# Unpadded first pointwise convolution in 24 tiles, with its padding made by the second quantisation

**Profiler page.** The page is one execution under the profiler, slowest core; times in us unless marked ns, Lnnn a source line. Parts: engine busy times, 40 slices in busy tenths (PEclk is TensorE's granted clock), DMA queues, the critical chain, the costliest instruction groups (busy, mean ns, idle before and its releaser), DMA issues.

```text
span 378.1 us, 7786 instructions
## 1 busy us (share of the span) xinstructions
PE 364.6 (96%) x2887; PEld 269.9 (71%) x2891; DVE 283.1 (75%) x521; ACT 234.6 (62%) x380; POOL 13.5 (4%) x17
## 2 busy tenths in 40 slices
PE   8989999999999999999999999999999898999986
PEld 7868877887697869787986979697785453455533
DVE  4847687847956893789389568936997799677986
ACT  5436849645953774386459537743965997277871
POOL 6000000020030001000000000000000000000000
PEclk9989999999999999999999999999999999999999
DMA  7846335224432533362244324133400000000005
GB/s 233 230 91 185 82 83 168 53 52 109 131 90 49 119 101 76 78 160 59 50 114 134 90 49 120 39 77 85 99 2 2 0 0 3 0 4 2 2 30 194
DMA packets 19678, 30.67 MB, mean 81 GB/s; under 512 B 4544, under 2 KB 11840, under 8 KB 19648
## 3 DMA queue, kind: packets, MB, share of 16 engines
q1 hardware_dynamic: 19008, 29.35, 29.5%
q10 hardware_dynamic: 640, 0.92, 1.1%
HBM read 10.86 MB, written 2.10 MB: 34 GB/s over the span
## 4 chain that ended last, share of the span: by engine, by line
PE 80%; DVE 7%; ACT 6%; DMA 3%; issue 2%; SPq 1%; DVEq 0%; ACTq 0%
PE sums_ps L778 27%; PE mix_ps L880 13%; PE ps L1396 9%; PE mix_ps L909 6%; PE sums_ps L836 5%; PE mix_ps L836 5%; PE mix_ps L884 4%; DMA D<-D 3%; PE ps L1448 3%; ACT q_I L1089 2%; ACT q_I L1091 2%; PE mix_ps L778 2%; PE mix_ps L918 2%; PE mix_ps L820 1%; DVE part L510 1%
## 5 line engine op out<-in xcount | busy, mean ns | idle before, releaser
L778 PE MATMUL sums_ps<-D,w_hl 128*128 128x480 f32 (+1 forms) x504 | 118.1, 388 | 1.1 <-DMA D<-D 1.1
L778 PEld LDWEIGHTS sums_ps<-D,w_hl 128*128 128x128 f32 x504 | 93.3, 188 | 27.1 <-issue 5.9
L880 PE MATMUL mix_ps<-mix_hl,F_hl 128*128 128x288 f32 x360 | 64.4, 296 | 0.4 <-ACT Y L402 0.4
L402 ACT ACTIVATE Y<-mix_ps 128x288 f32<-128x288 f32 x120 | 48.9, 410 | 21.6 <-PE mix_ps L884 9.7
L880 PEld LDWEIGHTS mix_ps<-mix_hl,F_hl 128*128 128x128 f32 x360 | 55.3, 190 | 2.3 <-ACT Y L402 1.1
L340 ACT ACTIVATE r<-sums_ps,bias_sb 64x512 f32<-64x512 f32 x28 | 19.1, 682 | 42.1 <-PE sums_ps L778 41.9
L510 DVE TENSOR_TENSOR part<-mix_ps,part 64x512 f32<-64x512 f32 x16 | 11.1, 693 | 37.0 <-PE mix_ps L836 36.7
L884 PE MATMUL mix_ps<-mix_hl,X 96*128 96x288 f32 x120 | 35.2, 298 | 0.0
L1396 PE MATMUL ps<-q_q,diag 64*64 64x512 bf16 x576 | 33.4, 389 | 0.1
L360 ACT ACTIVATE D<-part 64x512 fp32r<-64x512 f32 x16 | 10.7, 669 | 31.6 <-DVE part L516 31.6
L1097 ACT ACTIVATE q_I<-ps,w_bias 128x1024 f32 x20 | 21.2, 1110 | 14.5 <-PE ps L1396 14.5
(11 more groups left out here) (143 smaller groups left out, 509.2 us busy)
## 6 DMA issues: line engine op xcount, KB each, us to landing
D<-D SPq DMA_DIRECT2D x88, 112.0 KB, 2.3
x_own<-in_x_pads SPq DMA_DIRECT2D x16, 256.0 KB, 3.4
F<-r SPq DMA_DIRECT2D x64, 64.0 KB, 2.0
F<-in_x_mix SPq DMA_DIRECT2D x16, 128.0 KB, 2.5
F<-part SPq DMA_DIRECT2D x32, 64.0 KB, 2.0
xb<-in_x_res SPq DMA_DIRECT2D x8, 256.0 KB, 2.8
out<-q_res SPq DMA_DIRECT2D x7, 256.0 KB, 2.0
w_raw<-in_w_conv SPq DMA_DIRECT2D x6, 192.0 KB, 3.8
```

Source lines behind the costliest of these rows:

```text
L402: nc.scalar.activation(Y[:, u, g], banks(p, u)[:, g % 4, 0:MIX], ACT.Copy).then_inc(y_out, 1)
L778: last = nc.tensor.matmul(tap_out(conv_sums(s, u)[:, bank, :], d), w_hl[:, wp, n, d, :], tap_in(D[f][u][:, xp], d), start=start and d == 1 ...
L880: nc.tensor.matmul(y, F_hl[u][:, xp, h, k], mix_hl[:, wp], start=n == 0, stop=False, skip_group_check=True)
```

**Old kernel.**

| what | before |
|---|---|
| median of 3 runs | 379.82 us |
| profiled execution | 379.89 us, span 378.1 us |
| granted TensorE clock, mean | 0.995 of full speed |
| TensorE matmuls busy | 364.6 us (96%) |
| VectorE busy | 283.1 us (75%) |
| ScalarE busy | 234.6 us (62%) |
| GpSimd busy | 13.5 us (4%) |

**Reference program.**

```python
def _fake_quant(x, bits):
    qmax = 2.0 ** (bits - 1) - 1.0
    scale = jnp.maximum(jnp.max(jnp.abs(x)) / qmax, 1e-08)
    y = x / scale
    yq = jnp.clip(y + jax.lax.stop_gradient(jnp.round(y) - y), -qmax - 1.0, qmax)
    return yq * scale
...
def _qconv(x, w, stride=1, padding=0, groups=1):
    return _conv(_fake_quant(x, A_BIT), _fake_quant(w, W_BIT), stride=stride, padding=padding, groups=groups)
...
x = _L0_conv_ref(x, ...)          # the dense block
...
out = jax.nn.relu(_qconv(x, w1))
out = jax.nn.relu(_qconv(out, w2, stride=1, padding=1, groups=PLANES))
out = _qconv(out, w3)
return out + x
```

**Modification.** The first pointwise convolution works on the 16x16 values without their pad: 24 tiles of 1024 columns, two matmuls of 512 each; ScalarE evicts 18 and VectorE 6. `fields` has no pad. In partitions of odd row parity an image's rows are kept turned by one, the last row first. The second quantisation writes rows of 16 into fields of 17 in `q2`: an inner pass over 15 rows of each image, and two edge passes, which write the first stored row both into the first and into the last row of the field, each with a scale multiplied by a parity of the partition, so that one of the two becomes the pad row. The depthwise matmuls read the field at a flat offset, with one pad column between two rows. GpSimd writes the pad columns of `q2` once, at the end of the dense part, and no longer zeroes `fields` at the start. The copies of the last images are taken in steps of two, one and one. TensorE has one more filler matmul in the chain of maxima, which is one fold longer.

```diff
...
 FIELD = FS * FS
-CUT = 386
-SLOT = 3 * CUT
-assert SLOT >= BATCH * FIELD
+IMAGES = NB * BATCH
+WIDE = (IMAGES * FS + 1) * FS
...
-def fields_phase(keep, batch, m, q):
-    pi, pl = q // 2, q % 2
-    two = keep.fields[32 * q:32 * q + 32, batch, FIELD * m:FIELD * (m + 2)]
-    return two.rearrange("p (m l i) -> p m l i", m=2, i=FS)[:, :, pl:pl + PH, pi:pi + PH]
-def values_phase(keep, batch, m, q):
-    return keep.values[32 * q:32 * q + 32, batch, m:m + 2]
+def turned_rows(keep, batch, m, q):
+    k = slice(32 * q, 32 * q + 32)
+    fields, values = keep.fields[k, batch, m], keep.values[k, batch, m]
+    if q % 2 == 0:
+        return [(fields, values)]
+    return [(fields[:, :, 1:PH], values[:, :, 0:PH - 1]), (fields[:, :, 0:1], values[:, :, PH - 1:PH])]
...
         w_hi, w_ready = sem("w_hi"), sem("w_ready")
-        zeroed, fields_zeroed, ones_set = sem("zeroed"), sem("fields_zeroed"), sem("ones_set")
+        zeroed, ones_set = sem("zeroed"), sem("ones_set")
         w_quantised = sem("w_quantised")
...
-            nc.gpsimd.memset(keep.fields[:], 0.0).then_inc(fields_zeroed, 1)
             nc.gpsimd.memset(keep.minus_zero[:], -ZERO).then_inc(keep.made, 1)
...
+            for u in range(2):
+                pool.wait_ge(conv_done[u], PAIRS * 3)
...
-            act.wait_ge(sum_done, 2 * PAIRS - 2)
-            for q in range(4):
-                nc.scalar.activation(fields_phase(keep, NB - 1, 0, q), values_phase(keep, NB - 1, 0, q), ACT.Copy)
-            act.wait_ge(sum_done, 2 * PAIRS)
-            for q in range(4):
-                last = nc.scalar.activation(fields_phase(keep, NB - 1, 2, q), values_phase(keep, NB - 1, 2, q),
-                                            ACT.Copy)
+            for sums, m in ((2 * PAIRS - 2, slice(0, 2)), (2 * PAIRS - 1, slice(2, 3)), (2 * PAIRS, slice(3, 4))):
+                act.wait_ge(sum_done, sums)
+                for q in range(4):
+                    for fields, values in turned_rows(keep, NB - 1, m, q):
+                        last = nc.scalar.activation(fields, values, ACT.Copy)
             last.then_inc(keep.last_fields, 1)
...
                 for q in range(4):
-                    nc.vector.tensor_copy(fields_phase(keep, batch, m, q), values_phase(keep, batch, m, q))
+                    for fields, values in turned_rows(keep, batch, slice(m, m + 2), q):
+                        nc.vector.tensor_copy(fields, values)
...
                                             AX.X, ALU.add)
+                nc.vector.tensor_reduce(keep.parity[:], ident[:].rearrange("p (a b c) -> p b a c", a=2, b=2),
+                                        AX.XY, ALU.add)
                 for q in range(4):
...
                     sum_weights()
-                    dve.wait_ge(fields_zeroed, 1)
                 if has_finish(s):
...
+        q2 = sb("q2", [NP, 2, WIDE], BF16)
         stat = sb("stat", [NP, 3])
...
         w1_bias = sb("w1_bias", [NP, NG])
-        xq = sb("xq", [NP, NB, SLOT])
+        xq = sb("xq", [NP, NB, PX])
         x_low = xq[:].bitcast(BF16).rearrange("p b (n k) -> p (b n) k", k=2)[:, :, 0]
-        I = sb("I", [NP, NG, NB, SLOT], F16)
-        by_tile = I[:].rearrange("p g b (k n) -> p (g b k n)", n=CUT).rearrange("p (t n) -> p t n", n=2 * CUT)
-        x_cuts = xq[:].rearrange("p b (k n) -> p (b k) n", n=CUT)
-        f_cuts = fields[:].rearrange("p b (k n) -> p (b k) n", n=CUT)
+        I = sb("I", [NP, NG, NB, PX], F16)
+        by_tile = I[:].rearrange("p g b n -> p (g b) n")
+        x_fields = fields[:].rearrange("p b m l i -> p b (m l i)")
         Iq = I[:].bitcast(BF16)
         c1_peak = sb("c1_peak", [NP, len(C1_DVE) + 1])
-        c1_most = sb("c1_most", [NP, 2, 2 * CUT], F16)
+        c1_most = sb("c1_most", [NP, 2, PX], F16)
         c2_peak = sb("c2_peak", [NP, 3])
-        q2 = sb("q2", [NP, 2, NB, SLOT], BF16)
+        edge = sb("edge", [NP, 2])
         res = sb("res", [NP, 2, BATCH * PH * PH])
...
         q2_first, q2_ready = sem("q2_first"), sem("q2_ready")
+        pads_set, edge_ready = sem("pads_set"), sem("edge_ready")
         c2_done, c2_out = sem("c2_done"), sem("c2_out")
...
             act.wait_ge(scale_ready, 1)
-            nc.scalar.activation(xq[:, NB - 1, :], fields[:, NB - 1], ACT.Identity,
+            nc.scalar.activation(xq[:, NB - 1, :], x_fields[:, NB - 1], ACT.Identity,
                                  bias=keep.magic[:], scale=sc[:, 0, 3:4]).then_inc(xq_act, 1)
...
                     nc.scalar.activation(c1_tile(by_tile, n), c1_slot(ps, n), ACT.Relu,
-                                         bias=w1_bias[:, n // 6:n // 6 + 1]).then_inc(c1_out, 1)
+                                         bias=w1_bias[:, n // NB:n // NB + 1]).then_inc(c1_out, 1)
             act.wait_ge(scale_ready, 2)
...
+        @block.gpsimd
+        def _(pool):
+            nc.gpsimd.memset(q2[:].rearrange("p r (n i) -> p r n i", i=FS)[:, :, :, 0], ZERO).then_inc(pads_set, 1)
...
-            for cuts in (slice(0, 2), slice(2, 6), slice(6, 9)):
-                nc.vector.tensor_scalar(x_cuts[:, cuts], f_cuts[:, cuts], sc[:, 0, 3:4], IN_BF16,
+            for b in range(NB - 1):
+                nc.vector.tensor_scalar(xq[:, b], x_fields[:, b], sc[:, 0, 3:4], IN_BF16,
                                         ALU.mult, ALU.add).then_inc(xq_ready, 1)
...
             link(nc.vector.tensor_tensor(out=c1_most[:, 0], in0=c1_most[:, 0], in1=c1_most[:, 1], op=ALU.max))
-            link(nc.vector.tensor_tensor(out=c1_most[:, 1, 0:CUT], in0=c1_most[:, 0, 0:CUT],
-                                         in1=c1_most[:, 0, CUT:2 * CUT], op=ALU.max))
-            link(nc.vector.tensor_reduce(c1_peak[:, len(C1_DVE):], c1_most[:, 1, 0:CUT], AX.X, ALU.max))
+            link(nc.vector.tensor_tensor(out=c1_most[:, 1, 0:HALF], in0=c1_most[:, 0, 0:HALF],
+                                         in1=c1_most[:, 0, HALF:PX], op=ALU.max))
+            link(nc.vector.tensor_tensor(out=c1_most[:, 0, 0:HALF // 2], in0=c1_most[:, 1, 0:HALF // 2],
+                                         in1=c1_most[:, 1, HALF // 2:HALF], op=ALU.max))
+            link(nc.vector.tensor_reduce(c1_peak[:, len(C1_DVE):], c1_most[:, 0, 0:HALF // 2], AX.X, ALU.max))
             nc.vector.tensor_reduce(stat[:, 1:2], c1_peak[:], AX.X, ALU.max).then_inc(stat_ready, 1)
...
-            def quantise_halves():
-                two = 2 * FIELD
-                for at, ready in ((slice(0, two), q2_first), (slice(two, SLOT), q2_ready)):
-                    for b in range(2):
-                        nc.vector.tensor_scalar(q2[:, 0, b, at], I[:, 0, b, at], sc[:, 1, 3:4], ZERO,
-                                                ALU.mult, ALU.add).then_inc(ready, 1)
-            def quantise(g, par, batches=range(NB)):
-                for b in batches:
-                    nc.vector.tensor_scalar(q2[:, par, b], I[:, g, b, :], sc[:, 1, 3:4], ZERO,
-                                            ALU.mult, ALU.add).then_inc(q2_ready, 1)
+            def inner(g, par, images, ready):
+                nc.vector.tensor_scalar(
+                    field_rows(q2, par)[:, images, 1:PH, 1:FS], by_image(I, g)[:, images, 1:PH], sc[:, 1, 3:4], ZERO,
+                    ALU.mult, ALU.add).then_inc(ready, 1)
+            def edges(g, par, ready):
+                dve.wait_ge(edge_ready, 1)
+                for n, row in enumerate((0, PH)):
+                    nc.vector.tensor_scalar(
+                        field_rows(q2, par)[:, :, row, 1:FS], by_image(I, g)[:, :, 0], edge[:, n:n + 1], ZERO,
+                        ALU.mult, ALU.add).then_inc(ready, 1)
+            def quantise_first():
+                for b in range(2):
+                    inner(0, 0, slice(BATCH * b, BATCH * b + 2), q2_first)
+                edges(0, 0, q2_first)
+                for b in range(2):
+                    inner(0, 0, slice(BATCH * b + 2, BATCH * b + 4), q2_ready)
+                inner(0, 0, slice(BATCH * 2, BATCH * 4), q2_ready)
+            def quantise(g, par):
+                edges(g, par, q2_ready)
+                for b in range(0, NB, 2):
+                    inner(g, par, slice(BATCH * b, BATCH * (b + 2)), q2_ready)
...
-            quantise_halves()
-            quantise(0, 0, range(2, NB))
+            nc.vector.tensor_scalar(edge[:], keep.parity[:], sc[:, 1, 3:4], None, ALU.mult).then_inc(edge_ready, 1)
+            quantise_first()
             quantise(1, 1)
...
                 for h in range(2):
-                    nc.tensor.matmul(c1_slot(ps, n)[:, h], w_q[:, NP * (n // 6):NP * (n // 6) + NP],
-                                     minus_zero[:, 0:CUT], start=True, stop=False, skip_group_check=True)
+                    nc.tensor.matmul(c1_slot(ps, n)[:, h], w_q[:, NP * (n // NB):NP * (n // NB) + NP],
+                                     minus_zero[:], start=True, stop=False, skip_group_check=True)
...
                     pe.wait_ge(out_by, mine.index(n - 4) + 1)
-                if n < 6:
```

(45 more changed lines are left out.)

**Estimate beforehand.** The prediction took ScalarE's evictions to bound the first pointwise convolution and TensorE the depthwise stage: 379.8 - 3.6 (evictions) - 0.3 (sooner start) + 0.5 (closing folds) + 0.5 (parity and edges) = 376.9 us, range 374.8 to 378.8.

**Effect.** The kernel needs nearly the same time, 0.3% less.

The kernel after takes 378.32 us (median of 19 runs, 376.69 to 379.92), the kernel before, run beside it, 379.46 us: a ratio of 0.997, 95% interval 0.9956 to 0.9984. That is 1.14 us less; forecast were 2.9 us less. A second set of 12 runs gave 378.46 us and a ratio of 0.9968 (0.9947 to 0.9989).

The account below looks back on a forecast made before the run.

Parts of the forecast that it names:

- what was given back: Before the first depthwise matmul: wider closing folds and one more cost 0.5 us, the parity product and edge passes another 0.5.
- ScalarE's evictions alone set the first pointwise convolution: First pointwise convolution: waits run through ScalarE's evictions almost without a gap; 20.7 us become 17.1 us, 3.6 us less.
- The pitches: ScalarE's evictions in the first pointwise convolution: one per 0.70 us without bias, 0.79 with, become about 0.91 and 1.00 us.
- shrinks about alike: VectorE in the first pointwise convolution: 6 evictions and 7 folds of 2048 replace 8 and 12, shrinking about like ScalarE's share.
- ScalarE's sooner start: Before the first pointwise convolution: last copies of one image in place of two let ScalarE begin about 0.3 us sooner.
- the depthwise stage stays TensorE's: Depthwise stage: TensorE still sets it, 33.5 us for 6 groups, 5.6 us each, with VectorE's quantisation in its shadow.
- VectorE quantises a group: Depthwise stage: VectorE's quantisation of a group, 1.82 us before, handles fewer elements in four passes, staying near 1.5 us.
- The rival: Depthwise stage: misaligned rows of 16 cost VectorE four times as much, adding 14 us, to about 391; chance of slower 0.07.
- VectorE's copies of a pair of images: Dense part: VectorE gets about 0.3 us more per pair of images, in its idle time, so nothing in the sum.

**Why the prediction was right in its direction and wrong in its size.**

The prediction was 376.9 us, 2.9 us less than before; measured were 1.14 us less (378.32 against 379.46 us, ratio 0.997). The time lies in its range; the gain is 0.39 of the forecast one. Of the 1.76 us that are missing, the traces show 0.96 us: 0.85 us in the first pointwise convolution and 0.2 us in what was given back, less 0.1 us that the stages behind it gained. The other 0.8 us are the difference between these traces and the medians; they are left to the dense part, and their cause stays open.

- **The main cause.** The first pointwise convolution without its pad, 24 tiles of 1024 columns in place of 36 of 772, shortens the part from the start of the input's quantisation to the first depthwise matmul by 1.84 us (28.41 to 26.57 us in the traces), and what follows it changes by 0.15 us. The forecast for this part was 2.9 us. The stretch up to the end of VectorE's two closing folds (its last ones into the running maximum, one tile each, behind the folds of pairs) fell from 23.99 to 21.20 us, by 2.8 us, and from there to the first depthwise matmul it takes 0.95 us more (5.37 in place of 4.42 us): wider maxima and one more, and the edges.
- **The step that failed: that ScalarE's evictions alone set the first pointwise convolution, so that 3.6 us less on ScalarE and a start 0.3 us sooner are 3.9 us less.** The forecast put all 28 evictions of before on the chain of waits, but that chain left ScalarE at 312.67 us and ran through VectorE from 314.22 us on. The measured saving up to the first closing fold is 3.05 us (22.96 to 19.91 us). The pitches were right (0.91 and 1.00 us forecast, 0.92 and 0.99 us read at 306 and 313 us). But with ScalarE relieved the three engines are nearly even: for each three tiles VectorE needs 2.28 us, and TensorE and ScalarE move on every 2.21 us, ScalarE with a wait of 0.19 us in it. ScalarE's own stretch, from its first eviction to the end of its last, fell by 3.04 us (21.25 to 18.21 us). VectorE ends last, with one eviction and four folds, 5.1 us after its last tile has come (4.0 us before). Taking 14 offset matmuls (which put a constant into a tile ahead of its product) from TensorE shortened the stretch by only 0.33 us, although ScalarE then had 0.7 us more to do; halving six of VectorE's folds shortened it by 0.73 us; both together by 1.02 us, to 20.18 us. That is 3.8 us under the 23.99 us of before. It is near the forecast's 3.9 us only by chance, since ScalarE had 0.7 us more to do there and VectorE's folds left values out; but it shows that more than the measured saving came about only when the other two engines were relieved.
- **VectorE's share "shrinks about alike": right, and that was the trouble.** From its first eviction to the first closing fold it went from 19.73 us (299.26 to 318.99) to 16.23 us (300.30 to 316.53), but it began 3.68 us after the start of the input's quantisation in place of 3.23 us, since its first tile has 1024 columns and comes after wider ones.
- **ScalarE's sooner start: 0.3 us forecast, 0.08 us got.** Its copies of the last image end earlier, and it then waits 0.51 us for the scale. It quantises its share of the input 0.09 us after VectorE begins in place of 0.35 us, and then waits 0.20 us for TensorE. Its first eviction comes 1.53 us after the start of the input's quantisation in place of 1.61 us, because TensorE's first tile isn't there sooner.
- **What was given back: mis-sized slightly.** The closing folds and maxima went from 2.88 to 3.52 us, 0.64 us (0.5 forecast). From the second scale to the first depthwise matmul it takes 1.28 us in place of 0.70 us, 0.58 us (0.5 forecast).
- **That the depthwise stage stays TensorE's: right.** 33.40 us against 33.46 us. VectorE quantises a group in 1.75 us (337.46 to the end of the inner passes at 339.21) where it took 1.82 us; 1.5 us had been forecast. The rival, that rows of 16 written one element off at a pitch of 17 cost VectorE four times as much and bring the kernel to about 391 us, did not come: an inner pass of 1920 elements takes 727 ns, one of 1158 elements in a single run took 519 ns before, 0.27 ns per further element. The Trainium skill, on the page "Vector Engine (DVE) Microarchitecture Reference", section 5.1 on performance modes, says that 4-byte alignment makes no difference to the mode that VectorE takes; the trace agrees, with this 0.27 ns.
- **What stays open.** The traces put the quantised part and all behind it 1.94 us under before (83.86 us before and 81.92 us after, from the start of the input's quantisation to the end of the profiled execution's time), the medians only 1.14 and 1.25 us (379.71 against 378.46 us in the second set); 1.94 us would be a ratio of 0.9949, just under the interval of the first set and inside that of the second. The dense part, whose end was 0.59 us later in the profile, takes the rest; the forecast had put it at nothing. Its parts don't cost it by themselves as far as the traces reach: VectorE's copies of a pair of images grew by 0.14 us (1.71 to 1.85 us; 0.3 us forecast), but a pair that waits for no transfer takes 34.43 to 34.46 us in all eight profiles, with the copies of before or of after, and the last 6.25 us before the input's quantisation are the same in all. Of the 0.59 us, 0.31 us were there at 207 us, and in the last pair TensorE waited 0.4 us for a transfer in the kernel after and not in the one before. The whole times leave it open whether the change makes transfers later: the kernel before with the change's dense share alone (turned copies, no zeroing of whole fields, the last images copied sooner) had a ratio of 1.0006 (0.9981 to 1.0031), and with that share put back the kernel after took 378.33 us beside 378.46 us, with a ratio of 0.9954 (0.9931 to 0.9977) beside 0.9968 (0.9947 to 0.9989). How often the clock fell doesn't explain it either: among the executions of the second set with a mean granted clock of 0.999 or more the medians are 379.17 and 377.85 us, 1.32 us apart. The place of the tensors in memory, which changed too, wasn't tried.

**What to carry to other kernels.**

When the chain of waits lies on one engine, sum the work per tile of the others over the same stretch before counting what a relief of the first is worth: the gain ends where the second engine's sum begins, and the engine with work left after the last tile counts that work in full. Look also where the chain leaves that engine near the end of the stage. Relieve the engines one by one and together; with three nearly even engines each relief alone gives little and is stopped by the next engine (0.33 and 0.73 us alone, 1.02 us together, nearly their sum here). A stage that waits for no transfer repeated within 0.01 us here from profile to profile, so experiments on it are read from the trace, while whole times of this kernel spread over 3 us.

**What the hardware showed beyond that.**

The spread of the whole times comes from the dense part (the quantisation of the input, which follows it, began between 296.03 and 298.22 us in the eight profiles), and a piece of it from TensorE's clock: of the 19 executions of the kernel after, nine had a mean granted clock of 0.999 or more and a median of 377.43 us, ten a lower one and a median of 378.80 us. After TensorE had waited for a halo transfer early in the kernel, its granted clock fell in seven of the eight profiles. Windows of the kernel after in its second profile, and of the variant with the dense share put back (columns: stretch and length, then busy us and instructions of each engine, granted clock, share and rate of the DMA engines):

```profile
...
24.00:28.00 4.00, 4.00 (x13) 3.28 (x12) 1.09 (x3) 1.37 (x2) 0.00 (x0) 0.58 0.05 13
28.00:32.00 4.00, 4.00 (x20) 3.29 (x19) 3.33 (x8) 1.37 (x2) 0.00 (x0) 1.00 0.38 90
```
```profile
...
24.00:28.00 4.00, 4.00 (x20) 3.38 (x19) 2.39 (x5) 2.55 (x4) 0.00 (x0) 1.00 0.05 12
```

And TensorE's timelines of the same two kernels:

```profile
22.89 5.83 PE L779 MATMUL mix_ps<-D,w_hl 128*128 128x512 f32 x18 [2.16 <-DMA D<-D]
```
```profile
22.48 4.27 PE L779 MATMUL mix_ps<-D,w_hl 128*128 128x512 f32 x18 [1.70 <-DMA D<-D]
```

The same 18 matmuls took 5.83 us after a wait of 2.16 us, for most of 24 to 28 us at a granted mean of 0.58, so mostly at 1.2 GHz, and 4.27 us after a wait of 1.70 us at 2.4 GHz. In this pair of profiles a wait 0.46 us longer came with 1.56 us more for the same matmuls. The Trainium skill, on the page "TensorE: Matmul & The Clock Gate", names 1.2 and 2.4 GHz as the two levels; the two durations fit it in part, since not all of the 18 ran at the lower one. 

ScalarE's evictions with a bias per partition were 94 ns longer than those without (1122 and 1028 ns on 1024 elements). The Trainium skill, on the page "ScalarE: Activation LUTs", section "What ACT_TABLE_LOAD costs", gives about 93 ns for such an operand, and these rows agree; the means of the kernel before, on 772 elements, are 110 ns apart (990 and 880 ns).
